# Query weights loaded in pieces, rows taken up inside the shared layer, more slots for the gathered results, and the second attention's layer norm on ScalarE

### What is the reference?

```python
# x: (8, 2048, 1024) float32, one sequence of 2048 x 1024 per core
x = x + attn_a(layernorm(x))        # 16 heads, plain attention, out projection
x = x + ffn(layernorm(x))           # 8 experts, top 2 of 8 per row, + shared expert
x = x + attn_b(layernorm(x))        # causal, one k/v head, position bias from an MLP
x = x + ffn(layernorm(x))           # the same weights again

def ffn(x):
    scores = sigmoid(x @ gate_W) * route_scale
    w, idx = top_k(scores, 2); w = w / w.sum(-1)
    y = sum_k w[k] * (gelu(x @ W1[idx[k]] + b1) @ W2[idx[k]] + b2)
    return y + gelu(x @ Ws1 + bs1) @ Ws2 + bs2

def attn_b(x):
    xn = layernorm(x) * ln_g + ln_b          # a second norm on the normed x
    q = xn @ Wq * scale;  k, v = split(xn @ Wkv)   # Wq 1024 x 1024, Wkv 1024 x 128
    ...
    return layernorm(softmax(q @ k.T + bias, causal) @ v @ Wo)
```

### Which lines change?

1. `Wq` comes in eight pieces, four of them issued before the experts' fourth set of rows, four after expert tiles 9, 11, 13 and 15. Before it was one transfer after tile 6.
2. The first transposes of gathered rows are issued after the third of four groups of `shared2`, and their copy on VectorE after the twelfth tile of the shared layer's addition; the wait for the last of those additions moves behind the second tile's first layer.
3. `yg` has sixteen buffers instead of four: feed-forward 0 still uses two pairs of them, feed-forward 1 eight pairs, and one semaphore stands for a pair.
4. In attention b ScalarE does norm, shift and copy, and the norm of a tile is asked for before two query evictions; the transposes stand behind a projection instead of ahead of it; ScalarE also scales `Wq` by `ln_g`. VectorE keeps the combine, the statistics and the negated mean. The shift for feed-forward 1's norm moves to ScalarE too.

```diff
     yg = [cf(arD, 0, [1024]), cf(arD, 2048, [1024]), cf(arD, 4096, [1024]),
-          cf(arC, 6144, [1024])]
+          cf(arC, 6144, [1024]),
+          *(cf(arA, 2048 * i, [1024]) for i in range(12))]
...
+    NYG = (2, 8)
...
     def ln_transpose(t, st, lt):
         base = 2048 + (lt % 2) * 1024
         t.wait_ge(sm["ln_norm"], st * 16 + lt + 1)
+        if st == 2 and lt >= 2:
+            t.wait_ge(sm["ln_copy"], st * 16 + lt - 1)
...
+        if st >= 2:
+            v.wait_ge(sm["ln_aggr"], g + 1)
+            v.tensor_scalar(endneg[:, lt:lt + 1], lnmv[:, lt, 0:1], -1.0, None,
+                            op0=Alu.mult).then_inc(sm["ln_neg"], 1)
...
     def end_rstd(a, st, q, lt):
         g = (st - 1) * 16 + q
         a.wait_ge(sm["ln_aggr"], g + 1)
         a.activation(endlog[:, lt:lt + 1], lnmv[:, lt, 1:2], AF.Ln,
-                     bias=epsb[:], scale=1.0).then_inc(sm["ln_log"], 1)
+                     bias=eps2b[:] if st == 2 else epsb[:],
+                     scale=1.00001 if st == 2 else 1.0
+                     ).then_inc(sm["ln_log"], 1)
         a.wait_ge(sm["ln_log"], g + 1)
         a.activation(endrstd[:, lt:lt + 1], endlog[:, lt:lt + 1], AF.Exp,
                      scale=-0.5).then_inc(sm["ln_rstd"], 1)
+        if st >= 2:
+            a.wait_ge(sm["ln_rstd"], g + 1)
+            a.wait_ge(sm["ln_neg"], (st - 2) * 16 + q + 1)
+            a.activation(endshift[:, lt:lt + 1], endrstd[:, lt:lt + 1],
+                         AF.Identity, scale=endneg[:, lt:lt + 1]
+                         ).then_inc(sm["ln_shift"], 1)
 
...
+    def mid_norm(a, lt):
+        if lt >= 2:
+            a.wait_ge(sm["ln_trans"], 32 + lt - 1)
+        end_rstd(a, 2, lt, lt)
+        end_norm(a, 2, lt, lt)
+
+    def mid_copy(a, lt):
+        base = 2048 + (lt % 2) * 1024
+        a.wait_ge(sm["ln_trans"], 32 + lt + 1)
+        a.activation(xnT[:, :, ts(lt)],
+                     psB_bf[:, base:base + 1024].rearrange(
+                         "p (a c) -> p a c", a=8),
                      AF.Copy).then_inc(sm["ln_copy"], 1)
 
...
-        def results(i):
-            lt, c = i // 2, i % 2
-            if i >= 4:
-                e.wait_ge(sm["f_res"], f * 16 + (i - 4) // 2 + 1)
-            e.indirect_dma_start(yg[i % 4], None, YS, at(gidx, 16 * c + lt),
-                                 bounds_check=lim[2], oob_is_err=False
-                                 ).then_inc(sm["d_yg"][i % 4], 16)
+        def results(lt):
+            n = NYG[f]
+            if lt >= n:
+                e.wait_ge(sm["f_res"], f * 16 + lt - n + 1)
+            for c in range(2):
+                e.indirect_dma_start(yg[2 * (lt % n) + c], None, YS,
+                                     at(gidx, 16 * c + lt),
+                                     bounds_check=lim[2], oob_is_err=False
+                                     ).then_inc(sm["d_yg"][lt % n], 16)
 
...
+        if f == 0:
+            for a in range(4):
+                gpsimd_bweights(e, a)
...
-            if f == 0 and k == 6:
-                gpsimd_bweights(e)
+            if f == 0 and k in (9, 11, 13, 15):
+                gpsimd_bweights(e, 4 + (k - 9) // 2)
         for i in range(4):
             e.wait_ge(sm["d_ys"][i], ys_loads(f + 1, i) * 16)
-        for i in range(2 * NLT):
-            results(i)
-
-    def gpsimd_bweights(e):
-        e.wait_ge(sm["f_sw2"], 16)
-        e.dma_start(wq, Wqm.rearrange("a p c -> p a c")
-                    ).then_inc(sm["d_wq"], 16)
+        for lt in range(NLT):
+            results(lt)
+
+    def gpsimd_bweights(e, a):
+        e.wait_ge(sm["f_sw1" if a < 4 else "f_sw2"], 16)
+        e.dma_start(wq[:, a, :], Wqm[a]).then_inc(sm["d_wq"], 16)
 
...
+        e.wait_ge(sm["f_sgelu"], (f + 1) * 16)
         for lc in range(4):
             shared2(lc)
-        e.wait_ge(sm["f_sgelu"], (f + 1) * 16)
-        e.wait_ge(sm["f_sres"], (f + 1) * 16)
-        rows(0)
+            if lc == 2:
+                rows(0)
         for j in range(NTILE):
             if j + 1 < NTILE:
                 rows(j + 1)
             first(j)
+            if j == 1:
+                e.wait_ge(sm["f_sres"], (f + 1) * 16)
             if j >= 1:
                 second(j - 1)
...
-        e.wait_ge(sm["b_wscaled"], 1)
+        e.wait_ge(sm["b_wscaled"], 9)
         e.wait_ge(sm["b_bias_ev"], 1)
         for c in range(4):
             e.wait_ge(sm["ln_copy"], 32 + 4 * c + 4)
             tensor_bproj(e, c, 0)
             tensor_bvalues(e, c)
             for i in range(1, 9):
-                if c < 3 and i % 2 == 1:
-                    ln_transpose(e, 2, 4 * c + 4 + i // 2)
                 tensor_bproj(e, c, i)
+                if c < 3 and i % 2 == 0:
+                    ln_transpose(e, 2, 4 * c + 3 + i // 2)
...
     def scalar_attn_b(e):
-        for lt in range(4):
-            ln_rstd(e, 2, lt)
+        e.wait_ge(sm["b_bias_mm"], 1)
+        for k in range(8):
+            e.activation(wq[:, k, :], wq[:, k, :], AF.Identity,
+                         scale=lngT[:, k:k + 1]).then_inc(sm["b_wscaled"], 1)
+
+        def query(c, i):
+            n = c * 9 + i
+            e.wait_ge(sm["b_proj"], n + 1)
+            e.activation(qT[:, i - 1, ts(c, 512)], psA[:, ts(n % 4, 512)],
+                         AF.Identity, bias=bqk[:, i - 1:i], scale=1.0
+                         ).then_inc(sm["b_qev"], 1)
+
+        mid_norm(e, 0)
+        for lt in range(1, 4):
+            mid_norm(e, lt)
+            mid_copy(e, lt - 1)
+        mid_copy(e, 3)
         e.wait_ge(sm["b_bias_ev"], 1)
         for c in range(4):
-            for i in range(1, 9):
-                if c < 3 and i % 2 == 1:
-                    ln_rstd(e, 2, 4 * c + 4 + i // 2)
-                n = c * 9 + i
-                e.wait_ge(sm["b_proj"], n + 1)
-                e.activation(qT[:, i - 1, ts(c, 512)], psA[:, ts(n % 4, 512)],
-                             AF.Identity, bias=bqk[:, i - 1:i], scale=1.0
-                             ).then_inc(sm["b_qev"], 1)
+            for q in range(4):
+                if c < 3:
+                    mid_norm(e, 4 * c + 4 + q)
+                    if q >= 1:
+                        mid_copy(e, 4 * c + 3 + q)
+                query(c, 2 * q + 1)
+                query(c, 2 * q + 2)
+            if c < 3:
+                mid_copy(e, 4 * c + 7)
...
             i.then_inc(sm["f_sres"], 1)
+            if lt == 11:
+                rows(0)
...
+    def yg_loads(f, lt):
+
+        return 2 * (lt // 2 + 1) if f == 0 else 2 * (
+            (8 if lt % 8 < 2 else 0) + lt // 8 + 1)
+
     def vector_combine(e, f, lt):
-
+        n = NYG[f]
+        e.wait_ge(sm["d_yg"][lt % n], yg_loads(f, lt) * 16)
         for c in range(2):
-            i = 2 * lt + c
-            e.wait_ge(sm["d_yg"][i % 4], (f * 8 + i // 4 + 1) * 16)
             if c == 1:
                 e.wait_ge(sm["f_first"], f * 16 + lt + 1)
             op = e.scalar_tensor_tensor(
-                stream[:, lt, :], yg[i % 4], gwt[:, c, lt:lt + 1],
+                stream[:, lt, :], yg[2 * (lt % n) + c], gwt[:, c, lt:lt + 1],
                 stream[:, lt, :], op0=Alu.mult, op1=Alu.add)
             op.then_inc(sm["f_first" if c == 0 else "f_res"], 1)
 
...
-            e.tensor_scalar(wv[:, k, :], wv[:, k, :], lngT[:, k:k + 1],
-                            None, op0=Alu.mult)
-            i = e.tensor_scalar(wq[:, k, :], wq[:, k, :], lngT[:, k:k + 1],
+            i = e.tensor_scalar(wv[:, k, :], wv[:, k, :], lngT[:, k:k + 1],
                                 None, op0=Alu.mult)
         i.then_inc(sm["b_wscaled"], 1)
         e.wait_ge(sm["b_bias_mm"], 2)
         e.tensor_copy(bvb[:], psB[:, 128:192])
         e.tensor_copy(bqk[:], psB[:, 0:9]).then_inc(sm["b_bias_ev"], 1)
-        vector_combine(e, 0, 0)
-        e.wait_ge(sm["f_res"], 1)
-        ln_stats(e, 2, 0)
         for lt in range(NLT):
-            ln_norm(e, 2, lt)
-            if lt + 1 < NLT:
-                vector_combine(e, 0, lt + 1)
-                e.wait_ge(sm["f_res"], lt + 2)
-                ln_stats(e, 2, lt + 1)
-            ln_copy(e, 2, lt)
-            if lt >= 4:
-                vector_bkv(e, lt // 4 - 1, lt % 4)
+            vector_combine(e, 0, lt)
+            e.wait_ge(sm["f_res"], lt + 1)
+            end_stats(e, 2, lt, lt)
+            if lt >= 5:
+                vector_bkv(e, (lt - 5) // 4, (lt - 5) % 4)
+        vector_bkv(e, 2, 3)
         vector_bkv(e, 3, 0)
         vector_bkv(e, 3, 2)
...
-            if lt >= 1:
-                end_shift(e, 3, lt - 1, lt - 1)
             e.wait_ge(sm["b_res"], lt + 1)
             end_stats(e, 3, lt, lt)
-        end_shift(e, 3, NLT - 1, NLT - 1)
 
     with nc.Block() as block:
         block.tensor(tensor_prog)
```

(29 more changed lines are left out.)

### What does the profiler show before the change?

One profiled execution on the slowest core, in us unless ns is written; L12 is line 12 of the kernel. 1 busy time (PEld: TensorE's weight loads), 2 busy tenths in 40 slices (PEclk: granted clock), 3 DMA queues, 4 the chain that ended last, 5 costly groups with the idle time before them and its releaser, 6 DMA issues.

```text
span 2018.0 us, 33895 instructions; the slowest of 8 cores (2006.9 to 2018.0 us)
## 1 busy us (share of the span) xinstructions
PE 1578.3 (78%) x10859; PEld 752.6 (37%) x10859; DVE 1263.9 (63%) x1857; ACT 1129.3 (56%) x1749; POOL 295.0 (15%) x322
## 2 busy tenths in 40 slices
PE   3765888988889996999795578877777769999900
PEld 1332222222222233356473334444444333576600
DVE  1665588888888776544245784778676756444444
ACT  2665699999999857112121125789897771122200
POOL 1000000000000000225341210000000002355233
PEclk9888889988889895999897799789899879999955
DMA  7112543254432803428886434111220124388677
GB/s 169 56 17 30 82 65 53 48 74 64 58 57 45 96 8 119 157 85 250 260 267 204 155 110 85 53 64 64 85 64 22 46 81 154 114 271 269 243 257 263
DMA packets 77003, 235.28 MB, mean 117 GB/s; under 512 B 19357, under 2 KB 23965, under 8 KB 70562
## 3 DMA queue, kind: packets, MB, share of 16 engines
q0 software_dynamic: 39440, 128.00, 28.6%
q1 hardware_dynamic: 35090, 96.73, 13.6%
q10 hardware_dynamic: 2304, 8.39, 1.2%
HBM read 258.33 MB, written 83.96 MB: 170 GB/s over the span
## 4 chain that ended last, share of the span: by engine, by line
PE 55%; ACT 16%; issue 13%; DVE 8%; DMA 7%; POOL 1%; ACTq 0%; SPq 0%; DVEq 0%; POOLq 0%
PE psB L923 8%; PE psA L1072 8%; PE psB L1086 7%; ACT arC L1460 6%; DMA arD<-ys,arC 4%; PE psA L967 4%; ACT arD L1391 3%; PE psB L1045 3%; PE psA L1031 3%; PE psA L1148 3%; PE psB L938 2%; PE psA L871 2%; PE psA L1059 2%; PE psB L967 2%; DMA xnT<-w_b,widx 2%
## 5 line engine op out<-in xcount | busy, mean ns | idle before, releaser
L1426 ACT ACTIVATE arA<-psA,b1all 128x256 bf16<-128x256 f32 x184 | 77.3, 470 | 388.5 <-PE psA L1072 388.5
L1460 ACT ACTIVATE arC<-psA 128x1024 bf16<-128x1024 f32 (+1 forms) x320 | 265.2, 906 | 40.9 <-PE psA L1218 22.9
L923 PE MATMUL psB<-xnT,arC 128*128 128x512 bf16 x768 | 234.0, 398 | 7.3 <-DVE arA L1655 6.3
L1979 DVE TENSOR_TENSOR arD<-arC,arA 128x1024 bf16<-128x1024 bf16 (+1 forms) x320 | 189.6, 609 | 75.3 <-ACT arC L1460 60.4
L1866 DVE COPY arA<-psB 128x1024 f32<-128x1024 f32 x92 | 112.7, 1225 | 194.3 <-PE psB L1086 173.8
L1391 ACT ACTIVATE arD<-psA 128x1024 bf16<-128x1024 f32 x171 | 214.5, 1255 | 31.5 <-PE psA L971 31.4
L1677 DVE TENSOR_REDUCE Sa<-arC 128x1 f32<-128x1024 f32 x128 | 156.0, 1219 | 67.0 <-ACT arC L1397 65.5
L967 PE MATMUL psA<-arA 64*128 64x512 bf16 x342 | 143.7, 421 | 32.2 <-ACT arD L1391 17.8
L1677 DVE TENSOR_REDUCE Sa<-xn_tok 128x1 f32<-128x1024 f32 x128 | 156.0, 1219 | 15.1 <-ACT xn_tok L1397 10.7
L1218 PE MATMUL psA<-arA,arC 64*128 64x512 bf16 (+3 forms) x640 | 122.1, 374 | 37.6 <-ACT arC L1460 32.3
L1232 PE MATMUL psB<-arC,arD 128*128 128x65 bf16 x2176 | 128.0, 200 | 19.4 <-DVE arD L1979 16.7
(11 more groups left out here) (343 smaller groups left out, 2919.3 us busy)
## 6 DMA issues: line engine op xcount, KB each, us to landing
ys<-arA SPq DMA_DIRECT2D x92, 512.0 KB
w_b<-W_t POOLq DMA_DIRECT2D x16, 1024.0 KB, 19.7
stream<-x SPq DMA_DIRECT2D x16, 512.0 KB, 13.7
arA<-tbl SPq DMA_DIRECT2D x8, 1024.0 KB, 5.6
out<-stream ACTq DMA_DIRECT2D x16, 512.0 KB, 3.8
arC<-w_inT_t POOLq DMA_DIRECT2D x24, 256.0 KB, 3.9
xn<-arA SPq DMA_DIRECT2D x24, 256.0 KB, 2.0
arA<-tbl SPq DMA_DIRECT2D x8, 768.0 KB, 4.0
```

The source lines that it names most:

```text
L923: mm = e.matmul(ps, wring[:, j % 6, kk, :], xnT[:, kk, ts(lsub, 512)], start=(kk == 0), stop=(kk == 7))
L1460: e.activation(ering[:, r % 3, :, a:512], sbank(n)[:, :, a:512], AF.Exp, bias=-CSTAB, scale=0.125).then_inc(sm["b_exp"], 1)
L1979: e.tensor_tensor(pring[:, r % 4, :, a:512], ering[:, r % 3, :, a:512], ebv(g, x0, 512 - a), Alu.mult).then_inc(sm["b_mul"], 1)
```

### How long did it take before?

| what | value |
|---|---|
| time of the kernel, median of 3 | 2026.55 us |
| profiled execution, its own time | 2020.02 us |
| profiled execution, its span (slowest core) | 2018.0 us |
| PE, DVE, ACT, POOL busy | 78%, 63%, 56%, 15% |
| q0 (GpSimd's queue): bytes moved | 128.00 MB |
| feed-forward 0, expert tiles | about 880 to 1082 us |
| combine and projections of attention b | about 1082 to 1229 us |
| feed-forward 1, expert tiles | about 1733 to 1917 us |
| last combine and the output's stores | about 1917 to 2018 us |

### Faster or slower?

Faster: a run takes 3.3% less time than it did.

The changed kernel takes 1962.85 us (median of 4 runs, 1958.64 to 2011.3) against 2025.57 us for the kernel before, measured with it. The ratio is 0.967 with a 95% interval of 0.962 to 0.972: 62.7 us, or 3.3%, faster. The median was forecast at 1971 us, with 1956 to 1990 as the range.

What follows compares the result with a forecast made beforehand. Four places, each with its own limit: a queued weight load, the norm wait (then VectorE's pace), serial joints, and too few gather buffers. 16 + 23 + 6 + 14 = 59 us, 4 kept back, gives 1971 us, range 1956 to 1990.

Steps and rivals of the forecast that it cites:

- kept 4 back: Whole kernel: 4 us held back from the sum of 59 us for pieces that still delay a tile.
- The stall of feed-forward 0: Expert weights wait behind the one query-weight load: 14 us, plus 2 us for matmuls at the low clock after it.
- in pieces: Feed-forward 0: query weights in pieces, half issued during the shared layer, no longer block a tile; 14 us.
- The projections: Attention b: 12 tiles take 64 us, the last group 20, ending near 1206 instead of 1229 us: 23 us.
- VectorE's pace: Attention b's projections after the change: VectorE's combines, statistics, gaps and key and value evictions set 5.3 us a tile.
- ScalarE's round: Attention b's projections: norm, copy, two evictions and small steps on ScalarE need near 5.1 us, about as much as VectorE.
- TensorE's wait for the norm: Attention b's projections before the change: 25.8 us in 95 us, the next scale asked for only after a query's eviction.
- The tail: Last gathers: four buffers leave DMA at 0.82; with sixteen the share should near 0.95, 14 us gained.
- The joints: Shared layer to experts: serial addition, transposes, copy and slow first expert matmuls; 3 us per feed-forward, 6 in all.
- A slower kernel: ScalarE 7 us a tile, pieces delaying like one load, memory-bound tail: 2035 us; chance 0.01 for slower by over 1%.

### Why the forecast of 1971 us held, and where its steps were off

**What makes the kernel faster.** Four gains that don't overlap, read as stage lengths (medians of the eight cores) and each taken back, whole or in part, by a run of its own: 18.0 us from the query weights' place in GpSimd's queue, 16.8 us from the projections of attention b, 13.4 us in the tail, 8.6 us from the shift of feed-forward 1's norm. With 5.2 us at the joints of the shared layers and the experts (0.8, 3.3 and 1.1) and 0.7 us more before the projections they make the 62.7 us measured. The forecast had 16 + 23 + 14 + 6 = 59 and kept 4 back. So it counted on 55 and fell 7.7 short. The steps missed in both directions: 8.6 us of a gain that it did not see, 4 kept back and not needed, and 2 more from the stall, against 5.5 less from the projections and 1.4 less from joints and tail. That the time came out within 8 us is in part luck.

**The stall of feed-forward 0** was put at 16 us; the expert tiles went from 197.1 to 179.1 us. With the query weights put back as one load after expert tile 6 they took 196.7 us, and an expert's weights landed 33.81 us after their issue. The step named the load in front of the weights as cause, and that is right; "in pieces" is not: eight pieces issued together after tile 6 left the stage at 195.1 us. What pays is that half of the pieces go out during the shared layer and that the rest are spread over four later tiles; no run separates the two. The Trainium skill's page "DMA: Bandwidth & Descriptors", section "Two DMAs through the same engine are not ordered", says that within one queue of one DMA engine descriptors start in order. The two runs agree: the stall (33.81 us for an expert's weights with one load, 27.39 with eight pieces in its place) followed the bytes ahead in the queue, not the size of a transfer. Some cores still lose time: the expert tiles took 178.3 or 178.4 us on four cores and up to 182.8 us on another, whose chain holds 22.87 us of waiting for gathered rows; whether the pieces cause it was not tested.

**The projections** were to end 23 us earlier, and it was 17.5 (16.8 and 0.7). The stage length of 84 us was met with 84.2, but by luck: 12 tiles were put at 64 us and the last group at 20, and on the slowest core they took 67.7 and 16.3. The step that failed is VectorE's pace as the limit. VectorE had its 12 tiles done in 63.6 us, 5.3 a tile as forecast, but TensorE never waited for it in this stage, and ScalarE only 2.3 us. The chain of the stage runs through TensorE and ScalarE: TensorE was busy for 75.5 of 83 us, and stood 2.4 us at the start of each later group of four for ScalarE's last copy; its own work and this wait make the 5.6 us a tile. ScalarE's round within a group took 4.3 us and not 5.1. The 5.5 us that are missing lie mostly at the start, put at 1121 us when it had been 1125.7 in the kernel before, and in the core that was read, whose stage took 103.0 us before when the median was 101.0. From the last expert matmul to the first projection the kernel still needs 42.6 us against 43.3. The first combines wait for gathers, 6.91 and 10.22 us in the chain before and 7.58 and 8.27 now, and norm and copy of a tile take longer on ScalarE (1.24 and 1.01 us) than on VectorE (0.82 and 0.67).

**Why both halves are needed there.** The forecast named two limits, TensorE's wait for the norm and VectorE's pace, without saying what one alone would do. The new order in the kernel before, norm and copy still on VectorE, took as long as before (ratio 1.000, projections 101.2 us): VectorE's rounds took 6.1 us a tile, and 9.6 to 11.1 for the one at the start of each group, whose copy waits for the later transposes; TensorE then waited 13.6 us for copies at the groups' starts. Norm and copy on ScalarE with the old order gave 130.8 us, worse than the 101.0 of before: TensorE stood 3.2 to 3.3 us in nine of the twelve rounds (2.3 in the kernel before), and its granted clock was 0.88 on the traced core and as low as 0.73 on others, against 0.98 in the changed kernel, so that 16 matmuls took 4.6 to 5.9 us instead of 3.45. Together they give 84.2. The Trainium skill's page "TensorE: Matmul & The Clock Gate", section "Step-by-step: what each phase is for", says that matmuls stay in program order. The chain of that run agrees: projections that had all their data stood behind transposes that waited for a norm, 29.3 us in nine waits.

**The tail** was put at 14 us, and it was 13.4, with the share of the DMA over the last 58 us at 0.93, where 0.95 was forecast (95 us at 0.82 give 13 us at 0.95, not 14). The net is right and hides two terms. Within the changed kernel eight pairs instead of two are worth 22.6 us (84.2 against 106.8). The one semaphore for a pair costs 9.2 us with two pairs (106.8 against 97.6 for the same four buffers with a semaphore each), since two combines instead of one then lie in the loop from landing to next issue: the traced rounds took 12.6 us against 11.7, which makes 7 of the 9.2 us over eight rounds; the rest was not traced. The forecast did not see the second.

**The joints** of shared layer and experts were put at 3 us in each feed-forward, 6 in all, and it was 5.2, unevenly: 4.4 in feed-forward 1, where the wait for the last addition is gone and the first expert matmuls take 3.49 us instead of 4.62, and 0.8 in feed-forward 0. No run took this part back, so its cause is read from the chain and not shown; with other parts put back one at a time, the shared layer of feed-forward 0 took 77.7 to 79.6 us, so 0.8 is at the low end.

**What was missed** is the shift of feed-forward 1's norm, a few elements a tile, which the diff moves from VectorE to ScalarE. ScalarE had waited for it 16 times, 18.5 us in all, in a stage where it is busy for most of the time (84 of 102 us in the changed kernel). Attention b after its projections went from 427.2 to 418.6 us; with the shift put back it took 428.2 us, and ScalarE waited 19.4 us again. The forecast put this at nothing without a reason. It had read one row from the end of that stage, for the 1.240 us of a norm on ScalarE, and the last column of that row names this wait (0.4 us for VectorE's shift).

**A slower kernel** would have needed 7 us a tile on ScalarE, a stall as long as before and a tail bound by memory. None came: the projections' groups of four started about 22.5 us apart, 5.6 us a tile. The tail keeps the DMA at 1.00 of its time from 1900 to 1940 us now, but at about 330 GB/s.

### What carries over to other kernels?

A bulk load on a queue that also feeds a running stage should be placed by what stands behind it in the queue, not only cut up. When a producer moves to another engine, move its consumer in the in-order stream as well and price both halves: here each alone gave nothing in its stage or made it slower. Read the rows of every stage that a diff touches, also where it moves only some hundred nanoseconds of work: a round trip between two engines once a tile cost 8.6 us.

### What did the runs show beyond this?

With the transposes put back ahead of the projections, waits of 3.3 us cost more than themselves. On the traced core the projections took 123.2 us instead of 84.0: of these 39.2 us about 28 are waits for the norm and 11.6 are matmuls that took longer (TensorE busy for 88.1 us instead of 76.5), at a granted clock of 0.88 instead of 0.98. The eight cores had nearly the same waits and different clocks, and the time followed the clock: 123.2 and 124.0 us at 0.88, 127.4 to 132.0 at 0.78 to 0.81, 138.7 to 139.6 at 0.73 (from 1110 to 1220 us). Why some cores were granted less, no run shows.

With sixteen gather buffers a core moved 335 GB/s over 20 us with all eight cores in their tails, while the landing time of a gather rose from a median of 7.6 us to 19.6 us for 24 of the 32: the deeper queue gave throughput and not latency.
